# Inverse roots on GpSimd, squares added before their sums, and another order of ScalarE's tables in a one-core vision block

### What is the reference?

```python
tokens = _patchify(_shifted_concat(x), 16)          # 512 x 3840
h = _layernorm(tokens, gamma, beta) @ W + b         # norm 1: rsqrt(var + eps)
u = (h - mean(h)) / sqrt(var(h) + 1e-5)             # norm 2
z, xBC, dt = split(u @ W_in.T)
dt = softplus(dt + dt_bias)
x, B, C = split(silu(causal_conv4(xBC)))
y = _ssd(x * dt, -exp(A_log) * dt, B, C) + x * D    # chunk = 64 = one image
y = y * silu(z)
y = y * rsqrt(mean(y * y) + 1e-5) * norm_w          # norm 3, over 384
h = h + y @ W_out.T
u = (h - mean(h)) / sqrt(var(h) + 1e-5)             # norm 4
p, route = max and argmax of softmax(u @ Ws + bs)   # 9 experts
e_k = gelu(u @ W1[k] + b1[k]) @ W2[k] + b2[k]
out = h + (e_0 if route == 0 else p * e_route + (1 - p) * e_0)
```

### Which lines change?

All inverse roots become one GpSimd `pow(var + eps, -0.5)`. ScalarE no longer uses `Sqrt`: it starts with the exponent's table, fetches it again behind the squares, and fetches Gelu's behind the router's exponent. The three squares of a half are added on VectorE, and `y_sums` has one matmul per tile in place of three. `FILL` and the warm matmul ahead of `y_sums(0)` go. `ssd(1)` no longer waits for the fourth decay. VectorE's order around the gates and the mixing changes. TensorE also waits for the first variance before `keep_warm(WARM[1], 7)`.

```diff
@@ gpsimd
+            pool.memset(minus_half[:], -0.5).then_inc(minus_half_set, 1)
...
+            def inverse_root(tiles):
+                pool.tensor_tensor(rstd[:, tiles], var[:, tiles], minus_half[:, tiles], ALU.pow).then_inc(rstd_ready, 1)
+
             pool.wait_ge(dcol_ready, 2)
+            pool.wait_ge(minus_half_set, 1)
+            pool.wait_ge(var_ready, 1)
+            inverse_root(slice(0, TILES))
             for c in range(DC):
                 pool.tensor_scalar(skip[:, c], ident, dcol[:, c:c + 1], None, ALU.mult).then_inc(skip_ready, 1)
 
+            pool.wait_ge(eps_added, 1)
+            inverse_root(slice(0, TILES))
...
+            for half in range(2):
+                pool.wait_ge(var_ready, 2 + TILES + 3 * half)
+                inverse_root(PAIR[half])
+                pool.wait_ge(eps_added, 2 + half)
+                inverse_root(PAIR[half])
@@ scalar
-            fetch_table(ACT.Sqrt)
-            act.wait_ge(eps_set, 1)
+            fetch_table(ACT.Exp)
...
-            act.wait_ge(var_ready, 1)
-            root(slice(0, TILES), var[:])
...
-            act.wait_ge(var_ready, 1 + TILES)
-            root(slice(0, TILES), bna[:, :, 1], bias=eps[:])
...
-            fetch_table(ACT.Sqrt)
-            for half in range(2):
+            def square_gated(half):
                 for c in range(DC):
                     act.wait_ge(y_gated, half * DC + c + 1)
                     act.activation(sq[:, c, HALF[half]], acc[:, c, HALF[half]], ACT.Square).then_inc(y_squared, 1)
-            for half in range(2):
-                act.wait_ge(var_ready, 2 + TILES + half)
-                root(PAIR[half], var[:, PAIR[half]])
+            square_gated(0)
+            square_gated(1)
+            fetch_table(ACT.Exp)
...
-            act.wait_ge(var_ready, 5 + TILES)
-            root(PAIR[0], bna[:, PAIR[0], 1], bias=eps[:])
             keep_turned2(0)
             double_turned(0)
-            act.wait_ge(var_ready, 7 + TILES)
-            root(PAIR[1], bna[:, PAIR[1], 1], bias=eps[:])
-            fetch_table(ACT.Exp)
             keep_turned2(1)
...
             act.activation(ex[:], lg[:], ACT.Exp).then_inc(exp_ready, 1)
+            fetch_table(ACT.Gelu)
@@ vector
-            def rsqrt(tiles):
-                v, y, t = var[:, tiles], rstd[:, tiles], root_t[:, tiles]
-                roots[0] += 1
-                dve.wait_ge(root_ready, roots[0])
-                link(dve.reciprocal(y, t))
-                link(dve.scalar_tensor_tensor(t, y, -0.5, y, ALU.mult, ALU.mult))
-                link(dve.tensor_tensor(t, t, v, ALU.mult))
-                link(dve.scalar_tensor_tensor(y, t, 1.5, y, ALU.add, ALU.mult))
...
-                link(dve.tensor_scalar(var[:, r], bna[:, r, 1], EPS, None, ALU.add))
+                dve.tensor_scalar(var[:, r], bna[:, r, 1], EPS, None, ALU.add).then_inc(eps_added, 1)
-            def normalise(tiles, normed):
-                rsqrt(slice(tiles[0], tiles[-1] + 1))
+            def normalise(tiles, roots, normed):
+                dve.wait_ge(rstd_ready, roots)
...
+            def add_squares(half):
+                for c in range(1, DC):
+                    dve.wait_ge(y_squared, half * DC + c + 1)
+                    ins = dve.tensor_tensor(sq[:, 0, HALF[half]], sq[:, 0, HALF[half]], sq[:, c, HALF[half]], ALU.add)
+                    if c < DC - 1:
+                        link(ins)
+                    else:
+                        ins.then_inc(squares_added, 1)
...
             gate(0)
-            gate(1)
...
+            add_squares(0)
             gated_variance(0)
-            rsqrt(PAIR[0])
+            gate(1)
+            dve.wait_ge(rstd_ready, 3)
             mixed(0)
+            add_squares(1)
             mixed(1)
-            gated_variance(1)
             moments(0, TILES + 1)
             moments(1, TILES + 2)
             variances((0, 1))
-            rsqrt(PAIR[1])
+            gated_variance(1)
+            normalise((0, 1), 4, u2_ready)
+            dve.wait_ge(rstd_ready, 5)
             mixed(2)
-            normalise((0, 1), u2_ready)
+            keep_turned2(0)
             mixed(3)
             moments(2, TILES + 3)
-            keep_turned2(0)
             moments(3, TILES + 4)
             variances((2, 3))
-            normalise((2, 3), u2_ready)
+            normalise((2, 3), 6, u2_ready)
             keep_turned2(1)
@@ tensor
+            pe.wait_ge(var_ready, 1)
             keep_warm(WARM[1], 7)
...
-                for _ in range(FILL[i]):
-                    dummy(0, TOKENS // 2)
                 pe.wait_ge(M_ready, i + 1)
...
-                for c in range(DC):
-                    pe.wait_ge(y_squared, half * DC + c + 1)
-                    for n in range(2):
-                        i = 2 * half + n
-                        last = mm(ps[:, SUMS[half], n:n + 1], sq[:, c, i * P:(i + 1) * P], ones[:, 0:1],
-                                  start=(c == 0 and n == 0), stop=(c == DC - 1), skip_group_check=True)
+                pe.wait_ge(squares_added, half + 1)
+                for n in range(2):
+                    i = 2 * half + n
+                    last = mm(ps[:, SUMS[half], n:n + 1], sq[:, 0, i * P:(i + 1) * P], ones[:, 0:1], start=True, stop=True)
...
             ssd(0)
+            ssd(1)
             pe.wait_ge(decay_ready, TILES)
-            ssd(1)
             pe.wait_ge(xdt_ready, TILES)
             skip_term(1)
             ssd(2)
             ssd(3)
-            keep_warm(1, 0)
             pe.wait_ge(wout_scaled, DC)
             y_sums(0)
```

More of the change, by code:

```diff
@@ L64 @@
 TOKS = COUNTS + TILES * NR
-FILL = (0, 1, 1, 1)
 EPS = 1e-5
@@ L166, in vit_tower @@
         eps = sb("eps", [P, 1])
+        minus_half = sb("minus_half", [P, TILES])
         rstd = sb("rstd", [P, TILES])
         table_out = sb("table_out", [P, 1])
-        root_t = sb("root_t", [P, TILES])
         dtx = sb("dtx", [P, TILES, NH])
@@ L229, in vit_tower @@
         eps_set = sem("eps_set")
+        minus_half_set = sem("minus_half_set")
         mean_set = sem("mean_set")
@@ L259, in vit_tower @@
         var_ready = sem("var_ready")
-        root_ready = sem("root_ready")
+        eps_added = sem("eps_added")
+        rstd_ready = sem("rstd_ready")
         u_ready = sem("u_ready")
@@ L291, in vit_tower @@
         y_squared = sem("y_squared")
+        squares_added = sem("squares_added")
         y_sums_ready = sem("y_sums_ready")
@@ L523, in fetch_table @@
                 act.activation(table_out[:], ones[:, 0:1], f)
-            def root(tiles, v, **scale_bias):
-                act.activation(root_t[:, tiles], v, ACT.Sqrt, **scale_bias).then_inc(root_ready, 1)
             act.dma_start(vec[:], vec_d).then_inc(vec_loaded, 16)
             act.wait_ge(ones_set, 1)
-            fetch_table(ACT.Sqrt)
-            act.wait_ge(eps_set, 1)
+            fetch_table(ACT.Exp)
             act.wait_ge(vec_loaded, 16)
@@ L686, in link @@
                 dve.wait_ge(dve_done, done[0])
-            roots = [0]
-            def rsqrt(tiles):
-                v, y, t = var[:, tiles], rstd[:, tiles], root_t[:, tiles]
-                roots[0] += 1
-                dve.wait_ge(root_ready, roots[0])
-                link(dve.reciprocal(y, t))
-                link(dve.scalar_tensor_tensor(t, y, -0.5, y, ALU.mult, ALU.mult))
-                link(dve.tensor_tensor(t, t, v, ALU.mult))
-                link(dve.scalar_tensor_tensor(y, t, 1.5, y, ALU.add, ALU.mult))
             moments_done = [0]
@@ L765, in _ @@
                 centred(i)
-            dve.wait_ge(var_ready, 1)
-            rsqrt(slice(0, TILES))
+            dve.wait_ge(rstd_ready, 1)
             dve.wait_ge(beta_sums_ready, 1)
@@ L777, in _ @@
             variances((0, 1, 2, 3))
-            normalise((0, 1, 2, 3), u_ready)
+            normalise((0, 1, 2, 3), 2, u_ready)
             for half, bank in enumerate((1, 7)):
```

### What does the profiler show before the change?

The page is one execution under the profiler, slowest core; times in us unless marked ns, Lnnn a source line. Parts: engine busy times, 40 slices in busy tenths (PEclk is TensorE's granted clock), DMA queues, the critical chain, the costliest instruction groups (busy, mean ns, idle before and its releaser), DMA issues.

```text
span 135.4 us, 2421 instructions
## 1 busy us (share of the span) xinstructions
PE 123.6 (91%) x888; PEld 93.3 (69%) x888; DVE 67.1 (50%) x234; ACT 55.6 (41%) x129; POOL 33.8 (25%) x49
## 2 busy tenths in 40 slices
PE   5969999998999999999968997999999999999940
PEld 2246766753744457869926744999899999999930
DVE  1278882468467967724695284736711332031130
ACT  4154444115347997942126239200444314432400
POOL 2000006740000900000000003775286533532050
PEclk9999999999999999999999999999999999999998
DMA  3999999999999999910001100247362211100010
GB/s 70 383 402 421 386 298 257 311 319 320 310 313 306 310 294 287 285 46 0 0 0 61 60 0 0 67 110 135 92 142 53 57 31 35 29 23 0 4 35 19
DMA packets 11831, 21.23 MB, mean 157 GB/s; under 512 B 1672, under 2 KB 7226, under 8 KB 11818
## 3 DMA queue, kind: packets, MB, share of 16 engines
q1 hardware_dynamic: 10522, 18.95, 45.0%
q0 software_dynamic: 1152, 1.93, 7.1%
q10 hardware_dynamic: 144, 0.17, 0.8%
HBM read 19.51 MB, written 1.97 MB: 159 GB/s over the span
## 4 chain that ended last, share of the span: by engine, by line
PE 78%; DVE 7%; DMA 5%; ACT 4%; issue 2%; POOL 1%; SPq 1%; DVEq 0%; POOLq 0%; ACTq 0%
PE ps L1325 12%; PE ps L1312 8%; PE ps L1080 8%; PE ps L1295 6%; PE ps L1150 5%; PE ps L1316 5%; DMA arena<-wtok_dram 5%; PE ps L1042 4%; PE ps L1276 4%; PE ps L1168 4%; PE ps L1223 3%; PE ps L1176 2%; PE ps L1191 2%; PE ps L1085 2%; PE ps L1215 2%; ACT arena L649 2%
## 5 line engine op out<-in xcount | busy, mean ns | idle before, releaser
L657 ACT ACTIVATE arena<-ps,b 128x128 f32<-128x128 f32 x48 | 13.3, 375 | 28.2 <-PE ps L1316 28.2
L466 POOL DMA_INDIRECT arena<-expert_rows,tok_u x8 | 7.8, 977 | 38.4 <-DVE tok_u L938 36.3
L1325 PE MATMUL ps<-w,arena 128*128 128x192 f32 x96 | 17.0, 328 | 0.0
L1011 DVE SCALAR_TENSOR_TENSOR arena<-ps,arena 128x192 f32<-128x192 f32 x8 | 3.3, 418 | 25.3 <-PE ps L1325 21.7
L1325 PEld LDWEIGHTS ps<-w,arena 128*128 128x128 f32 x96 | 15.4, 190 | 0.2
L736 DVE SCALAR_TENSOR_TENSOR arena<-arena,vec 128x192 f32<-128x192 f32 (+1 forms) x31 | 12.7, 418 | 3.2 <-ACT arena L539 2.4
L1080 PEld LDWEIGHTS ps<-arena 128*128 128x128 f32 (+1 forms) x64 | 10.3, 189 | 5.5 <-DVE arena L736 3.7
L1080 PE MATMUL ps<-arena 128*128 128x193 f32 (+1 forms) x64 | 12.2, 337 | 1.6 <-DVE arena L736 1.6
L1085 PE MATMUL ps<-ones,mean 128*128 128x512 f32 (+1 forms) x24 | 12.3, 628 | 1.4 <-POOL mean L425 1.4
L481 POOL DMA_INDIRECT out<-arena,tok_w x8 | 8.0, 1005 | 16.7 <-DVE arena L1011 15.8
L1312 PE MATMUL ps<-xr,w1a 128*128 128x128 f32 x96 | 12.0, 275 | 0.0
(11 more groups left out here) (189 smaller groups left out, 189.4 us busy)
## 6 DMA issues: line engine op xcount, KB each, us to landing
w<-w_dram SPq DMA_DIRECT2D x9, 576.0 KB, 12.8
w1a<-w1a_dram SPq DMA_DIRECT2D x9, 384.0 KB, 10.4
arena<-wtok_dram SPq DMA_DIRECT2D x7, 480.0 KB, 8.1
w1b<-w1b_dram SPq DMA_DIRECT2D x18, 96.0 KB, 11.0
arena<-xT_dram SPq DMA_DIRECT2D x3, 512.0 KB, 7.6
win<-win_dram SPq DMA_DIRECT2D x1, 676.5 KB, 14.3
token_base<-h SPq DMA_DIRECT2D x4, 96.5 KB, 3.2
expert_rows<-u SPq DMA_DIRECT2D x1, 384.0 KB, 2.6
```

Source lines behind the costliest of these rows:

```text
L657: last = act.activation(hT[:, j % 2, f * P:(f + 1) * P], ps[:, l1_bank(j, f), l1_cols(f)], ACT.Gelu, bias=bias[:, f:f + 1])
L1325: last = mm(ps[:, 4 + j % 2, 0:D], hT[:, j % 2, f * P:(f + 1) * P], w2[:, expert(j), f], start=(f == 0), stop=(f == FC - 1))
```

### How long did it take before?

| | |
|---|---|
| median of three runs | 137.13 us |
| the profiled execution | 137.34 us |
| its span in the profile | 135.4 us |
| TensorE matmul, weight load | 123.6 us (91%), 93.3 us (69%) |
| VectorE | 67.1 us (50%) |
| ScalarE | 55.6 us (41%) |
| GpSimd | 33.8 us (25%) |

### Did it help?

The edit saved 3.8% of the run time.

| | before | after |
|---|---|---|
| median | 137.16 us (137.02 to 138.62, 4 runs) | 132.25 us (131.86 to 132.51, 4 runs) |
| ratio, with its 95% interval | | 0.9617 (0.9546 to 0.9687) |
| the profiled execution, its span | 137.34 us, 135.4 us | 132.51 us, 130.7 us |
| TensorE matmuls | 123.6 us, 888 | 120.2 us, 864 |
| VectorE / ScalarE / GpSimd busy | 67.1 / 55.6 / 33.8 us | 64.7 / 51.7 / 38.8 us |

The kernel is faster by 4.9 us, inside the range of 130.0 to 133.3 and 0.95 us above the time forecast.

What follows compares the result with a forecast made beforehand. The chain of waits was taken to run almost wholly through TensorE. Gains of 0.5 (first layer norm), 4.6 (scan tail) and 0.75 (router) make 5.9; 137.1 less 5.9 is 131.3 us, range 130.0 to 133.3.

Steps and rivals of the forecast that it cites:

- Norm 2's power wins 0.5 us: First layer norm: a GpSimd power of about 0.5 us replaces root and four Newton links; first normalised tile 0.5 us earlier.
- The token norm waits for the beta sums anyway: Token norm: its root waits for the beta sums in any case, so the power there wins nothing.
- Fills and warm matmul go, 2.8 us: Scan tail: three fills (0.63, 0.44, 0.63) and the warm matmul (1.06) leave TensorE's order, 2.8 us won.
- Shorter sums win 1.6, a new wait takes 0.5: Scan tail: column sums shrink from 12 matmuls to 4 per row, 1.6 us won; second sums wait about 0.5.
- Fewer links behind the last projection win 0.7: After the last output projection: TensorE waits for fewer links, about 0.7 us comes back.
- the 4.6 forecast: Scan tail in all: fills and warm matmul, shorter sums less the new wait, and fewer links, together 4.6 us won.
- Gelu's load behind the exponent, 0.75 and not 1.28: Router: Gelu's load (1.28 us) moves under TensorE's work; bias matmuls then wait for other work, so 0.75 us won.
- The strongest way to no gain, a falling clock: Second layer norm: TensorE's clock falls while waiting, later matmuls stretch some 5 us, about 136.5 us; chance within 2% 0.08.

### Why the time fell by 4.9 us, and why the forecast was a microsecond too low

**The main cause.** The largest part is matmuls on constants that stood in TensorE's program with nothing to hide behind. With three fills among the scan's matmuls and a warm matmul behind them taken out of the kernel before, and nothing else, it took 134.57 us against 137.18; put back into the changed kernel, together with the wait of `ssd(1)` for the fourth decay that they need, they cost 2.4 us (134.61 against 132.25). The second part is the power in norms 3 and 4, worth 1.9 us. The whole can be read as steps between runs:

| step | us |
|---|---|
| before, without fills and warm matmul | 137.18 to 134.57: 2.61 won |
| all the rest of the change (Gelu's early fetch, added squares, the new order), still no power | to 133.70: 0.87 won |
| power for norms 3 and 4 | to 131.81: 1.89 won |
| power for norms 1 and 2 | to 132.25: 0.44 lost |

The second and third steps compare runs on two chips, whose medians of before (137.18 and 137.27 us) differ by 0.1 us. Gelu's early fetch alone is 0.77 of the second step, so the added squares and the new order win almost nothing as long as the roots stay on ScalarE and VectorE. The traces agree: from norm 2's first transpose to the first expert's first matmul it is 36.89 us before, 34.18 without fills, 34.08 with all but the power, and 32.49 with the power in norms 3 and 4.

**Norm 2's power wins 0.5 us: missed, it loses.** The forecast took 0.5 us for the power with its hops, from GpSimd additions of 0.33 on two columns. The power on 128x4 took 1.03 us. The root on ScalarE and four links that it replaced ran in 1.2 us from the last variance to the first tile; with the power it is 1.35. An addition was no measure of a power on that engine.

**The token norm waits for the beta sums anyway: missed in the profiled execution.** The forecast put the token norm's root at nothing, since the beta sums end later. But its power stands in GpSimd's program behind the scaling of `wout` (2.24 us), which waits for a transfer. That scaling started at 25.65 us after and at 24.17 before; in the eight traces of this study it ranged from 24.17 to 26.09. The power ended at 29.52, behind the beta sums, and the first token tile started at 29.55 in place of 29.27. In the trace of the changed kernel with the sums by three matmuls the scaling started at 25.27, the power ended at 29.15 and the first token tile started at 29.20: there nothing was lost. So it hangs on when the transfer lands, which was not seen in each timed run, and the spread of the times doesn't settle it: the changed kernel's four spread over 0.65 us, the four with the early roots off GpSimd over 0.15, but the four with the sums by three matmuls, which have the early powers too, over 0.12.

Together the two powers account for the 0.44 us that the kernel gains without them. Norm 2's first transpose starts at 33.80 to 34.18 us in the four traces with the early powers and at 33.65 to 33.74 in the four without, 0.3 later in the mean, so the size is less sure than the sign. With 0.5 promised and 0.44 lost, this is nearly all that the forecast missed (its terms add up to 5.85, so 131.25 us).

**Fills and warm matmul go, 2.8 us: held.** 2.4 to 2.6 measured. Their 2.76 us of TensorE time are not all won, since the sums then wait for squares: in the kernel before without them, the first row of sums starts behind a wait of 0.14 us and takes 1.47 us in place of 1.23.

**Shorter sums win 1.6, a new wait takes 0.5: mis-sized.** Net 1.1 was forecast for one matmul per tile in place of three. With three again and no additions the changed kernel took 132.50 us, so the additions bring 0.25 us, hardly more than the scatter (0.5 by the stretch in the traces). The forecast saw the wait for the second sums (0.43 measured) but not the one ahead of the first (0.55): there the first of two additions of 0.44 us waits for the second square, they end at 58.87, some 0.6 after the last square, and TensorE idles meanwhile. Work moved from a busy engine onto the chain that the engine then waits for is won only in part.

**Fewer links behind the last projection win 0.7: held, somewhat more.** From the end of the last output projection to the first expert's first matmul, 2.90 us became 1.89, 1.0 won. Before, VectorE did two Newton chains in turn from 66.96 to 68.84, the second of them behind the last projection; now it does none. What stands there first is a warm matmul of TensorE's own (0.86 us from 64.74), which the change left in. The two normalised tiles were done at 64.84, and the transposes began at 65.60: by an estimate from these two times up to 0.7 us more could be won by taking it out, which no run tried.

**The root's table load ahead of the squares: left out of the forecast.** Here lies the power's real worth: it is a little shorter than root and links (0.70 us for 128x2 against 1.05, from 62.60 to 63.65 in the trace of before), but it runs on an idle engine, and it takes the root's table load (1.28 us) from in front of the squares. Without any power, in the same new order, the kernel took 133.70 us; with it in norms 3 and 4 alone, 131.81. How the 1.89 us divide between the load and the links was not measured. The scan's tail, from the first skip matmul to the first expert, won 4.4 of the 4.6 forecast. That sum came out partly by luck: the shorter sums brought much less than their term, and the power with the table load, which no term held, made up for it.

**Gelu's load behind the exponent, 0.75 and not 1.28: held.** From the first expert's first matmul to the bias matmuls the traces give 0.74; without the fetch the kernel took 133.02 us, 0.77 more. The bias matmuls (79.57) now follow TensorE's third low half (from 78.51, 1.06 us) without a wait. The load took 1.28 us each time, and the next activation began within 0.02 us of its end. The Trainium skill, "ScalarE: Activation LUTs", section "What ACT_TABLE_LOAD costs", has 1283 ns for the load and some 1380 ns of drain with every switch to another set. The trace agrees on the load and shows no such drain: before the change the load at 80.28 us followed a matmul that ended at 80.21, and the Gelu began at 81.58. The measurement decides.

**The strongest way to no gain, a falling clock: not in this kernel.** It was to fall, without fills, while TensorE waits at the second layer norm. The granted clock is at 1.00 in all three stretches of the changed kernel's tail. It did fall elsewhere, as the last section tells.

### What carries over to other kernels?

Matmuls that only fill time are worth a test by themselves: take them out first, alone, before reading a gain into the cleverer parts of a change. An operation moved to an idle engine is worth what it frees (here a table load and links on the engines of the chain), not its own length, so move it where the freed engine is on the chain and leave it where it isn't; and read what stands ahead of it in the idle engine's program, since it inherits those waits. Price an operation from a row of the same operation, or bound it widely.

### What did the runs show of the hardware?

A GpSimd power of one vector by another took 1.03 us for 128x4 and 0.70 us for 128x2, where additions on 128x2 took 0.2 to 0.37: time goes with the elements even at this size.

Behind a short wait of TensorE for the first Gelu the granted clock fell in one trace. The kernel before without its fills, in its profiled execution, waited 0.75 us for the Gelu at 80.84; here are stretches of 2 us of that trace (columns: stretch, its length, busy time and instructions of TensorE's matmuls, its weight loads, VectorE, ScalarE and GpSimd, then granted clock, DMA share, GB/s; from 86 us on the clock is at 1.00 again):

```profile
80.00:82.00 2.00, 1.25 (x12) 0.45 (x10) 0.86 (x6) 2.00 (x6) 1.12 (x1) 0.94 0.00 0
82.00:84.00 2.00, 2.00 (x13) 1.56 (x7) 1.33 (x6) 0.60 (x2) 1.39 (x3) 0.50 0.21 53
84.00:86.00 2.00, 2.00 (x11) 2.00 (x10) 0.95 (x6) 0.00 (x0) 1.53 (x2) 0.71 0.37 89
```

The granted clock was full up to 81.5 us, fell as TensorE took up work again at 81.59, and stayed at 0.50 for some 3 us, that is at 1.2 in place of 2.4 GHz, and the first 24 down matmuls took 5.4 us in place of 4.1; that execution took 136.23 us, the others of that kernel 134.44 to 134.84. The same wait of 0.75 us left the clock at 1.00 in the profiled executions of the kernel before and of the changed kernel without Gelu's early fetch, so the wait alone doesn't decide. The Trainium skill, "TensorE: Matmul & The Clock Gate", Part 1, says that the default state is throttled, at 1.2 GHz, and that activity releases it, to 2.4. The two levels agree with the 0.50 and 1.00 of this trace.

Over all runs, of 33 executions that load Gelu's table at the first Gelu (before, before without fills, changed without the fetch), 10 were 0.6 us or more above their median; of 20 executions with the early fetch none was over 0.3 us above it. Only one of the 10 was seen in a trace. The mean granted clock of the whole execution is on record for nine of them, 0.973 to 0.985, and for nearly all the others, 0.985 to 0.997. That points the same way, but the groups touch, so that the clock is the cause in the other nine is likely and not shown.
